# Moving loads, low parts, statistics and one router product in an adaLN attention and mixture-of-depths kernel

### What does this kernel compute?

```python
mod = (silu(c) @ wmod).reshape(8, 6, 1, 512)          # sa, ca, ga, sb, cb, gb
ga, gb = ((2 * (g >= 0) - 1) * maximum(abs(g), 0.25) for g in (ga, gb))
h = layernorm(x) * (1 + ca) + sa
q, k, v = ((h @ W + b).reshape(8, 16, 32, 1024) for W, b in ...)
attn = softmax(einsum('bhdt,bhds->bhts', k, v) * temperature)
x = x + ga * einsum('bhdt,bhts->bhds', q, attn).reshape(8, 1024, 512)
h = layernorm(x) * (1 + cb) + sb
scores = h @ w_router                                  # top 512 of 1024 tokens of a batch
w, idx = sigmoid(top_scores), top_idx
h[idx] += w * (gelu(h[idx] @ W1 + b1) @ W2 + b2)       # W1 512 x 2048, W2 2048 x 512
out = x + gb * h
```

### What does the change do?

- The product with the router row of a group's first half stands behind pair 15 in place of pair 14.
- Low parts 0 and 1 of the weights are made by VectorE with one instruction each (in the last body at pair 7, and after the last query normalisation) in place of two GpSimd instructions each.
- The statistics of the last two groups of rows stand at steps 0 and 5 of the first feed-forward batch in place of 5 and 9; GpSimd's order of row work, of storing the kept tokens and of gathering is changed accordingly.
- ScalarE issues the four loads of the late modulation weights before the split of Wq in place of after the four value copies. GpSimd's `begin_x(2)` stands behind its wait for the first copies.
- Sync stores the modulation at the head of the first body and loads the gates ahead of the transposes; it loads the scores earlier within its body, and stores the rows of the last body but one ahead of `load_kept(1)`.
- `x2` becomes two tensors and exchanges its later roles with `hbuf` (the float16 rows, the even update buffer); the waits for these follow.

```diff
--- before.py
+++ after.py
@@ -199,8 +199,7 @@
         nmax = sb("nmax", [P, PROBS], F32)
         rsum = sb("rsum", [P, 2, 4], F32)
         rinv = sb("rinv", [P, 2, 4], F32)
-        x2_all = sb("x2", [P, 2, SUBS, D], F32)
-        x2 = [x2_all[:, i] for i in range(2)]
+        x2 = [sb(f"x2_{i}", [P, SUBS, D], F32) for i in range(2)]
         stats2 = sb("stats2", [P, SUBS, 6], F32)
         mv2 = sb("mv2", [P, SUBS, 2], F32)
         var2 = sb("var2", [P, SUBS], F32)
@@ -245,8 +244,8 @@
         b2_row = spare[:, 15, :]
         gb_b2 = sb("gb_b2", [P, D], F32)
 
-        rows_hi, rows_lo = (hbuf[:, i].rearrange("p s n -> p (s n)").bitcast(F16).rearrange("p (k n) -> p k n", k=KT) for i in range(2))
-        y = [x2_all[:].rearrange("p a b n -> p (a b) n"), base[:].rearrange("p a b n -> p (a b) n")]
+        rows_hi, rows_lo = (x2[i][:].rearrange("p s n -> p (s n)").bitcast(F16).rearrange("p (k n) -> p k n", k=KT) for i in range(2))
+        y = [hbuf[:].rearrange("p a b n -> p (a b) n"), base[:].rearrange("p a b n -> p (a b) n")]
 
         ff2 = [sc[:, 1 + k // 2, (k % 2) * D:(k % 2 + 1) * D] for k in range(KT)]
         ff = [sc[:, 0, k * D:(k + 1) * D] for k in range(2)]
@@ -257,7 +256,6 @@
         s_gb = [sem(f"s_gb{i}") for i in range(2)]
         w_hi = sem("w_hi")
         w_lo = sem("w_lo")
-        s_wide = sem("s_wide")
         s_d = sem("s_d")
         s_s8 = sem("s_s8")
         s_kept = [sem(f"s_kept{i}") for i in range(2)]
@@ -540,18 +538,20 @@
                     sp.wait_ge(w_lo, j - 1)
                 sp.dma_start(stage[:, j % 2], src).then_inc(s_stage[j], 16)
 
-            def load_gates(b):
-                sp.wait_ge(acc_free, b * (GB * SUBS) + 2)
-                sp.dma_start(rows[:, 0, :], mod_rows[b, 0].partition_broadcast(P)).then_inc(s_ga, 16)
-
             def body(b, last):
                 ahead = [number(b * GB + g + 3 if g + 3 < GB else ((b + 1) % B) * GB + (g + 3) % GB) for g in range(GB)]
                 before = [number(b * GB + g - 1 if g >= 1 else ((b + B - 1) % B) * GB + GB - 1) for g in range(GB)]
                 batch_before = number((b + B - 1) % B)
                 for g in range(GB):
 
-                    if g == 0 and b:
-                        load_gates(b)
+                    if g == 0:
+                        if b == 0:
+                            store_modulation()
+                        sp.wait_ge(acc_free, b * (GB * SUBS) + 2)
+                        sp.dma_start(rows[:, 0, :], mod_rows[b, 0].partition_broadcast(P)).then_inc(s_ga, 16)
+                    if b * GB + g == RANK_FROM:
+                        sp.wait_ge(s_sc, 16 * 2)
+                        load_scores(0)
                     if last and g == GB - 2:
                         sp.wait_ge(s_ht, NG)
                         load_weights(0)
@@ -567,12 +567,6 @@
                     sp.wait_ge(x2_done, b * GB + g + 1)
                     if not (last and g >= GB - 3):
                         load_x((g + 3) % 4, ahead[g])
-                    if g == 0 and b == 0:
-                        store_modulation()
-                        load_gates(b)
-                    if b * GB + g == RANK_FROM:
-                        sp.wait_ge(s_sc, 16 * 2)
-                        load_scores(0)
                     if last and g == GB - 1:
                         load_weights(1)
                         load_weights(2)
@@ -611,12 +605,12 @@
                     for kt in range(KT):
                         sp.dma_start_transpose(fT16[n % 2][a][:, :, kt * P:(kt + 1) * P], half[:, kt, :]).then_inc(s_ft, 16)
 
+            sp.wait_ge(post_done, NG)
+            store_rows(NG - 2, (NG - 2) % 2)
             load_kept(1)
             load_weights(7)
             for n in ORDER:
                 if n == 0:
-                    sp.wait_ge(post_done, NG)
-                    store_rows(NG - 2, (NG - 2) % 2)
                     sp.wait_ge(post_done, NG + 1)
                     store_rows(NG - 1, (NG - 1) % 2)
                     sp.wait_ge(s_dot, 2 * NG + 3)
@@ -932,6 +926,8 @@
             a.then_inc(s_temp, 1)
             act.wait_ge(s_bias, 2)
             evac_kv(0, 0, 1, None, kv_first[0])
+            for cc in range(CC):
+                act.dma_start(wb_stage[cc], w_mod[cc * P:(cc + 1) * P, 2 * D:6 * D]).then_inc(s_wb[cc], 16)
             act.wait_ge(s_w[2], 16)
             act.wait_ge(s_wsplit, 4)
             nc.scalar.activation(wq16[:, 0], w_stage[2], ACT.Identity, scale=WS).then_inc(s_wsplit, 1)
@@ -942,8 +938,6 @@
             act.wait_ge(first_split, 3)
             for blk in range(P // DH):
                 act.dma_start(stacks[0][DH * blk:DH * (blk + 1), 1, 0, :], v16[0:DH, blk % 2, :]).then_inc(s_stk[1][0][0], 16)
-            for cc in range(CC):
-                act.dma_start(wb_stage[cc], w_mod[cc * P:(cc + 1) * P, 2 * D:6 * D]).then_inc(s_wb[cc], 16)
             act.wait_ge(s_in, 2 * 16)
             for i in range(2):
                 evac_q(0, i, i + 1, q_first[i])
@@ -1008,8 +1002,7 @@
 
                 act.wait_ge(s_gh[n % 2], 16 * KT * (n // 2 + 1))
                 if n == FIRST_BY_DMA:
-                    for i in range(2):
-                        act.wait_ge(s_st[i], 128 * (NG // 2 + i) + 16)
+                    act.wait_ge(post_done, NG + 1)
                 else:
                     act.wait_ge(s_ft, 16 * 2 * KT * (n - 2))
                 nc.scalar.activation(rows_hi, hs[n % 2], ACT.Identity).then_inc(rows_hi_done, 1)
@@ -1220,7 +1213,6 @@
 
             def low_part(j):
                 k = j // 2
-                dve.wait_ge(w_lo, j)
                 dve.wait_ge(w_hi, j + 1)
                 if j % 2 == 0:
                     hi, lo = (w1_16[:, z, :, k * D:(k + 1) * D] for z in range(2))
@@ -1292,7 +1284,7 @@
                             stats_of_x((g + 3) % 4, (p - 9) // 4, b * 64 + 64 * ((g + 3) // 4 + 1))
                         if p == 14 and load:
                             aggregate(b * GB + g + 4)
-                        if p == 14 and not end:
+                        if p == 15 and not end:
                             dve.wait_ge(s_hm, b * (3 * GB) + 3 * g + 2)
                             dot_router(0, b, g)
                         if p == 12 and 0 <= b * GB + g - RANK_FROM < COUNTS:
@@ -1302,6 +1294,8 @@
                         if last and g == 1 and p == 14:
                             dve.wait_ge(s_tok, 3)
                             find_slots(nc, dve, r, r.tokens[:, 0:TB, :], only)
+                        if end and p == 7:
+                            low_part(0)
                         if end and p == PAIRS - 1:
                             kept_low(0, CC - 1, aux[0])
 
@@ -1309,6 +1303,7 @@
                 body(b, False)
             body(LAST, True)
             q_over_sums(B, -1, PAIRS // 2 - 1)
+            low_part(1)
             gated(B, -1, 1)
 
             def count_tile(n, t):
@@ -1329,11 +1324,9 @@
 
                 par = n % 2
                 if n == 0:
-                    dve.wait_ge(post_done, NG + 1)
-                    dve.wait_ge(s_b, 32)
-                if n == 1:
                     for i in range(2):
                         dve.wait_ge(s_st[i], 128 * (NG // 2 + i) + 16)
+                    dve.wait_ge(s_b, 32)
                 dve.wait_ge(s_gb[par], 16 * (n // 2 + 1))
                 nc.vector.tensor_tensor(gb_b2[:], gb_row[:, par], b2_row, ALU.mult).then_inc(s_gbb2, 1)
                 for kt in range(KT):
@@ -1375,11 +1368,11 @@
                     if n == 0:
                         if f in LOW_AT and f <= 2:
                             low_part(LOW_AT[f])
-                        if f == 5:
+                        if f == 0:
                             for s in range(SUBS):
                                 stats_of_x2(LAST, GB - 1, s)
                             aggregate2(LAST, GB - 1)
-                        if f == 9:
+                        if f == 5:
                             dve.wait_ge(s_xh2, NG)
                             for s in range(SUBS):
                                 stats_of_x2(B, 0, s)
@@ -1574,7 +1567,6 @@
 
                 wait_alone(qn_done, b * (GB * PAIRS // 2) + g * (PAIRS // 2) + j + 2)
 
-            begin_x(2)
             for k in range(2):
                 pool.wait_ge(s_stk[k][0][1], 128)
 
@@ -1592,16 +1584,7 @@
                     nc.gpsimd.indirect_dma_start(bs[par][:, kt, :], None, src,
                                                  bass.IndirectOffsetOnAxis(kept_i[:, par, kt:kt + 1], 0)).then_inc(s_gbs[par], 16)
 
-            def low_part(j):
-
-
-                wide = stage[:, j % 2]
-                lo = w1_16[:, 1, :, 0:D] if j == 0 else w2_16[:, 1, 0:4, :]
-                hi = w1_16[:, 0, :, 0:D] if j == 0 else w2_16[:, 0, 0:4, :]
-                pool.wait_ge(w_hi, j + 1)
-                nc.gpsimd.tensor_scalar(wide, wide, WS, None, ALU.mult).then_inc(s_wide, 1)
-                pool.wait_ge(s_wide, j + 1)
```

(10 more changed lines are left out.)

### What did one profiled run look like?

One profiled execution on the slowest core, in us unless ns is written; L12 is line 12 of the kernel. 1 busy time (PEld: TensorE's weight loads), 2 busy tenths in 40 slices (PEclk: granted clock), 3 DMA queues, 4 the chain that ended last, 5 costly groups with the idle time before them and its releaser, 6 DMA issues.

```text
span 2254.6 us, 35231 instructions
## 1 busy us (share of the span) xinstructions
PE 2204.0 (98%) x12410; PEld 841.5 (37%) x12410; DVE 1876.2 (83%) x2885; ACT 1425.7 (63%) x2478; POOL 1407.8 (62%) x1178
## 2 busy tenths in 40 slices
PE   6999999999999999999999999997999999999998
PEld 3333333333333333333333333331444444444443
DVE  6999999999999999999999999999884563563533
ACT  3788888888888888888888888888321111111110
POOL 6878887777887788877888787874552302312300
PEclk9999999999999999999999999999999999999999
DMA  8443355353345434434533543443332112212200
GB/s 258 98 101 87 88 114 108 85 116 88 84 100 114 89 92 109 92 94 106 100 86 92 125 83 93 96 83 115 110 102 71 61 48 71 73 36 71 70 29 19
DMA packets 218864, 206.06 MB, mean 91 GB/s; under 512 B 139256, under 2 KB 139288, under 8 KB 218176
## 3 DMA queue, kind: packets, MB, share of 16 engines
q1 hardware_dynamic: 208176, 174.12, 33.9%
q0 software_dynamic: 9728, 25.23, 3.7%
q10 hardware_dynamic: 784, 4.47, 0.6%
HBM read 71.37 MB, written 43.19 MB: 51 GB/s over the span
## 4 chain that ended last, share of the span: by engine, by line
PE 56%; DVE 32%; POOL 5%; issue 3%; ACT 3%; DMA 0%; ACTq 0%; SPq 0%; POOLq 0%; DVEq 0%
DVE nmax L1149 22%; PE sc L854 13%; PE sc L841 13%; PE acc L700 10%; PE sc L651 10%; PE pj L675 7%; POOL x L1537 3%; PE pj L663 3%; ACT probs L922 2%; DVE qn L1201 2%; DVE stats L1183 2%; DVE dot_out L1169 1%; DVE x L1178 1%; DVE rinv L1196 1%; POOL hbuf L1546 0%
## 5 line engine op out<-in xcount | busy, mean ns | idle before, releaser
L922 ACT ACTIVATE probs<-sc,nmax 128x1024 f32<-128x1024 f32 x1024 | 1137.8, 1116 | 232.9 <-DVE nmax L1149 223.6
L1149 DVE TENSOR_REDUCE nmax<-sc 128x1 f32<-128x1024 f32 x1024 | 1206.1, 1214 | 31.6 <-PE sc L651 28.3
L700 PE MATMUL acc<-probs,qn 128*32 128x512 f32 x4096 | 545.8, 605 | 5.0 <-DVE x L1178 2.6
L1025 ACT ACTIVATE probs<-sc,b_col 128x512 f32<-128x512 f32 x128 | 87.9, 687 | 523.8 <-PE sc L841 481.5
L663 PE MATMUL pj<-room 128*128 128x512 f16 x1500 | 385.5, 379 | 3.8 <-POOL room L1490 2.9
L854 PE MATMUL sc<-room,probs 128*128 128x512 f16 x1536 | 352.1, 379 | 0.7 <-DVE room L1229 0.7
L651 PE MATMUL sc<-stacks 128*128 128x512 f16 x1024 | 308.2, 383 | 10.7 <-ACT probs L922 9.1
L651 PE MATMUL sc<-room 128*128 128x512 f16 x1024 | 307.9, 382 | 7.0 <-ACT probs L922 3.4
L1367 DVE CAST probs<-probs 128x512 f16<-128x512 f32 x128 | 62.2, 486 | 276.1 <-ACT probs L1025 230.8
L854 PEld LDWEIGHTS sc<-room,probs 128*128 128x128 f16 x1536 | 150.2, 98 | 182.2 <-DVE room L1229 1.2
L663 PEld LDWEIGHTS pj<-room 128*128 128x128 f16 x1500 | 143.7, 98 | 187.6 <-ACT room L893 12.1
(11 more groups left out here) (170 smaller groups left out, 2311.6 us busy)
## 6 DMA issues: line engine op xcount, KB each, us to landing
stacks<-room SPq DMA_DIRECT2D x512, 64.0 KB, 2.0
room<-room SPq DMA_DIRECT2D x508, 64.0 KB, 2.0
h_rows<-hbuf SPq DMA_DIRECT2D x132, 128.0 KB
out<-base SPq DMA_DIRECT2D x132, 128.0 KB
room<-in_L_attn_x SPq DMA_DIRECT2D x96, 128.0 KB, 2.8
rows<-mod_rows SPq DMA_DIRECT2D x32, 256.0 KB, 4.7
room<-in_L_ffn_W SPq DMA_DIRECT2D x8, 1024.0 KB, 5.1
f_lo<-first_rows SPq DMA_DIRECT2D x16, 256.0 KB, 3.9
```

The costliest lines, as they stand in the source:

```text
L700: mm = nc.tensor.matmul(acc[at:at + DH, :], qn[:, (p // 2) % 2, p % 2, h2, :], probs[:, (2 * p + h2) % PROBS, half * D:(half + 1) * D], st ...
L922: nc.scalar.activation(probs[:, u % PROBS, :], slot(b, g, ring_at(p, h2)), ACT.Exp, bias=nmax[:, u % PROBS:u % PROBS + 1], accum_out=rsum[ ...
L1025: nc.scalar.activation(g32[:, f % 2, :], ff[f % 2], ACT.Gelu_apprx_tanh, bias=b1_col[:, f:f + 1], scale=1.0 / WS).then_inc(gelu_done, 1)
L1149: nc.vector.tensor_reduce(nmax[:, u % PROBS:u % PROBS + 1], slot(b, g, ring_at(p, h2)), AX.X, ALU.max, negate=True).then_inc(max_done, 1)
```

### How long did it take before?

| | |
|---|---|
| median of 3 runs | 2258.48 us (2256.3 to 2258.6) |
| the profiled execution | 2256.3 us, span 2254.6 us |
| PE busy | 2204.0 us (98%) |
| DVE busy | 1876.2 us (83%) |
| ACT busy | 1425.7 us (63%) |
| POOL busy | 1407.8 us (62%) |

### What did the forecast say?

The prediction took VectorE to set the pace in the attention loop, busy 1351.9 of 1400 us. Its terms, -4 -2 +0 +2 = -4 us on 2258.5, gave 2254.5 us, range 2246 to 2263.

### Faster or slower?

The kernel now needs 1.1% more time.

The change made the kernel slower: 2283.91 us median (2282.88 to 2284.6) against 2258.54 us in the same comparison, a ratio of 1.0112 (95% interval 1.0099 to 1.0126), or 25.4 us. The profiled execution took 2283.22 us with a span of 2281.5 us, 26.9 us more than the span before.

What follows compares the result with a forecast made beforehand.

Steps and rivals of the forecast that it cites:

- The router product: Attention loop: product behind pair 15 closes part of such gaps, 28 bodies, perhaps half of 0.31 us each, -4 us.
- The start: Earlier modulation loads spare TensorE's 2.74 us wait, but key and value copies may land 1 to 2 us later; net -2 us.
- The hand-over to the feed-forward stage: VectorE takes two low parts of 2.3 us each, GpSimd loses two passes of 5.4 us; about even, +0.
- The first feed-forward batch: First step: moved statistics add 1.7 us to the chain through ranking counts to a low part TensorE awaits; +2 us.
- the unlikely other side: First copies 4 us later, GpSimd passes beside ranking counts, TensorE waits 5 us more, no loop gain: 2265 us; slower 0.16.
- The exchanged buffers gain nothing: Later feed-forward is TensorE alone, so exchanging the buffers' roles was to gain nothing; no term in the sum.

### Why was the prediction wrong?

The prediction was 2254.5 us, 4 us faster; the kernel took 2283.91 us, 25.4 us slower. The main cause is a step that the sum did not have at all: the order of transfers on the Sync engine, which cost 12 to 13 of the 25.4 us. Most of the rest, 9.6 us, came in the first feed-forward batch, for which the sum had 2.

- **Left out: the Sync engine's order, 12 to 13 us.** The engine issues in program order, and a wait at the head of a body holds all that follows. In the first body the store of the modulation waits until 71 us for VectorE's gates; eight transposes that were ready at 60 us, 10.7 us to issue, and the load of x stood behind it, so VectorE waited 6.63 us for x. In the seventh body Sync waited 10.2 us for a store of 4-byte scores ahead of the same transfers, and VectorE waited 2.92 us for x. Behind the first wait TensorE, idle for 6.24 us, ran at a granted clock of 0.50, which by the trace added about 2 us. The trace puts 13.1 us on these two places. With Sync's order of these bodies alone put back the kernel took 2270.33 us, 12.1 us of the 25.4 less, and both waits were gone. The prediction could have seen this: the diff moves a wait on a VectorE result ahead of loads that VectorE needs.
- **The router product: sign wrong.** Moving the product with the router row behind pair 15 was to close gaps before the row maxima and gain 4 us. The gaps did shrink, VectorE's idle time there from 19.1 to 13.0 us, but the product now ran beside a GpSimd normalisation and took 878 ns in place of 733. The bodies from the eighth to the last lost 2.0 us. With the product alone put back they lost 0.3 us, and the total fell by 1.5 us, which is within the scatter.
- **The start: -2 us forecast, +1.6 in the trace.** The modulation weights, issued early, were to save TensorE a wait and to delay the first copies by 1 to 2 us. The wait went, but the first scores came 6 us later, at 46.29 us against 40.23. GpSimd's work on the next tokens, moved behind its wait for these copies, started 5 us later, which the sum left out. With the loads alone put back the kernel took 2285.47 us (2280.66 to 2290.68), so their effect on the total is open. No trace with this start shows the gain of 2 us: pair 3 of the first body was between 0.15 us early and 4.42 us late.
- **The hand-over to the feed-forward stage: about even, as forecast.** Two low parts more on VectorE and two long GpSimd passes less: between the last body and the first gelu the kernel after was 17.05 and then 17.31 us late.
- **The first feed-forward batch: +2 us forecast, +9.6 measured.** The chain forecast, statistics ahead of the ranking counts ahead of a low part that TensorE waits for, was the right one. What was mis-sized is what the earlier statistics set off: GpSimd's row passes of 2.4 us now run beside the counts and hold up VectorE's cast (2.60 us in place of 0.42), subtraction (2.71, 0.69) and low part (4.43, 2.28). TensorE waited 7.1 us, and after each long wait ran twelve matmuls in 4.45 us in place of 2.75 at a granted clock of 0.79. The prediction named this stretching and 5 us more of waiting, but only as the unlikely other side. With those passes moved behind the counts, and the load and the second statistics that hang on them put back, the batch lost 1.4 us in its first thirteen steps in place of 10.2; a gather that then came late hid that in the total (2283.08 us).
- **"The exchanged buffers gain nothing" was half of it.** They bind the order: with Sync's order, the product's place and GpSimd's row order put back and the buffers still exchanged, the first update waited for the stores of the last rows, TensorE stood 5.8 us, and the kernel took 2269.45 us. With the buffers put back as well it took 2260.72 us.

The last run closes the account: with Sync's order, the product's place, GpSimd's row order (with the load and the gather that hang on it) and the buffers put back, a ratio of 1.0009 (1.0000 to 1.0019) is left, 2.3 us. How the 9.6 us of the batch would divide between the passes and the buffers in one kernel with nothing else changed was not run, nor was GpSimd's moved start put back alone.

### What carries over to other kernels?

Read a change to an issuing engine as a change to every transfer behind it: for each wait that moves up, list what now stands behind it, how long that takes to issue, and which engine needs it. Starting GpSimd work earlier isn't free where VectorE sets the pace: ask which VectorE instructions with SBUF inputs it will then run beside, and what waits for those. Where several moves hang together (a buffer's role, a wait, an order), one of them put back alone can be slower than all or none.

### What did the runs show of the hardware?

- Eight DMA transposes of 64 x 512 float16 took the Sync engine 10.2 to 10.8 us to issue, 1.3 us each; a 64 KB copy took about 0.7 us.
- A store of 1,024 scores of 4 bytes each landed 10.2 us after its issue.
- Four 64 KB copies behind 4 MB on ScalarE's queue took 5.06 us to issue in place of 2.73, and landed after a median of 6.4 us in place of 2.2.
- A VectorE cast of 128 x 512 took 2.60 us beside a GpSimd float32 pass in place of 0.42, and a GpSimd pass beside VectorE's low part 4.28 us in place of 2.4, while the row maxima, which read PSUM, kept their mean of 1.21 us.
- After a wait of 6.24 us TensorE's granted clock was 0.50 from 91 to 97 us. After waits of 3.47 and 2.96 us TensorE's granted clock was 0.79 over the next 8 us, a mix of its 1.2 and 2.4 GHz levels, and twelve matmuls took 1.7 us more.
